# Attention in groups of two pairs of heads, with each pair's turned probabilities copied by one engine

## The diff under test

Steps are now taken two at a time. TensorE's order in a group is: scores, turn, scores, (filler), turn with half the rows; then output, (filler), queries of two pairs with the full array; then values. Scores get four banks. The bank of the queries is gone: the queries of two pairs go into the two turned banks, between two turns. Both turned banks of an odd pair are copied by ScalarE, those of an even pair by VectorE, each in one instruction of 1024 elements; the queries of two pairs are copied by one instruction on each of the two engines. Sums are inverted for two heads at once. Fillers use the bank of the attention (even steps) or one of the scores (odd steps); turns and values run one to two steps later, and PLAN and ENDING are re-arranged. The core of the diff:

```diff
-CUT = PAIRS + 2
+CUT = PAIRS + 4
...
-        scores = ctx.enter_context(nc.psum_tensor("scores", [P, SCORE_BANKS, RT, S], F32))
+        scores = ctx.enter_context(nc.psum_tensor("scores", [P, 4, RT, S], F32))
-        q_ps = ctx.enter_context(nc.psum_tensor("q_ps", [P, 2, S], F32))
...
+            def all_turned(n):
+                wait(pe, turned_taken[0], (n + 1) // 2)
+                wait(pe, turned_taken[1], n // 2)
...
             def pair_scores(seg, s):
-                wait(pe, exp_done, seg.pair(s) * 2 - heads_of_others(s))
+                wait(pe, exp_done, 2 * seg.pair(s) - 2)
+                if first_of_two(s):
+                    wait(pe, proj_taken, seg.taken(seg.plan.values(), s))
...
-            def queries(seg, s, bank=q_ps, free=None):
+            def queries(seg, s, start=None):
-                wait(pe, q_taken, seg.pair(s) if free is None else free)
+                bank = turned[:, s % 2] if start is None else start_q[start]
+                if start is None:
+                    all_turned(seg.pair(s) - LEAD - 1 - s % 2)
...
             def pair_turn(seg, s, j):
                 if j == 0:
-                    for taken in turned_taken:
-                        wait(pe, taken, seg.pair(s))
+                    all_turned(seg.pair(s))
+                    if not first_of_two(s):
+                        pe.wait_ge(q_taken, min(seg.pair(s) + 7, LAYERS * STEPS))
...
             def steps(seg, final=False):            # TensorE
-                for s in seg.steps:
-                    if had:
-                        pair_turn(seg, s - 1, 0)
-                        pair_turn(seg, s - 1, 1)
-                    pair_scores(seg, s + 1)
-                    if asked:
-                        queries(seg, s + LEAD)
-                    fill(seg, s)
-                    if first_of_two(s):
-                        if attended:
-                            output(seg, s - 4)
-                            output(seg, s - 3)
-                    else:
-                        if valued:
-                            pair_values(seg, s - 3)
-                            pair_values(seg, s - 2)
+                for s in seg.steps[::2]:
+                    pair_scores(seg, s)
+                    if early:
+                        pair_turn(seg, s - 3, 0)
+                        pair_turn(seg, s - 3, 1)
+                    pair_scores(seg, s + 1)
+                    fill(seg, s)
+                    if had:
+                        pair_turn(seg, s - 2, 0)
+                        pair_turn(seg, s - 2, 1)
+                    if attended:
+                        output(seg, s - 6)
+                        output(seg, s - 5)
+                    fill(seg, s + 1)
+                    if asked:
+                        queries(seg, s + LEAD)
+                        queries(seg, s + LEAD + 1)
+                    if valued:
+                        pair_values(seg, s - 4)
+                        pair_values(seg, s - 3)
...
             def take_turned(seg, s):                # ScalarE, odd pairs
-                nc.scalar.activation(probsT_half(seg.pair(s), 1), whole_half(1), ACT.Copy).then_inc(turned_taken[1], 1)
+                nc.scalar.activation(probsT_pair(seg.pair(s)), whole, ACT.Copy).then_inc(turned_taken[1], 1)
...
+                    if attended:                    # ScalarE, one group
+                        take_atts(seg, s - 6)
+                    if early:
+                        take_turned(seg, s - 3)
+                    evict(seg, s)
+                    exps(seg, s, 0)
+                    exps(seg, s, 1)
+                    evict(seg, s + 1)
+                    if asked:
+                        take_q(seg, s + LEAD)
+                    exps(seg, s + 1, 0)
+                    exps(seg, s + 1, 1)
...
             def take_turned(seg, s):                # VectorE, even pairs
-                nc.vector.tensor_copy(probsT_half(seg.pair(s), 0), whole_half(0)).then_inc(turned_taken[0], 1)
+                nc.vector.tensor_copy(probsT_pair(seg.pair(s)), whole).then_inc(turned_taken[0], 1)
...
-                nc.vector.reciprocal(row_inv[:, slot, :], row_sum[:, slot, :]).then_inc(inv_ready, 1)
+                heads = slice(seg.slot(s, 0), seg.slot(s, 0) + 2)
+                nc.vector.reciprocal(row_inv[:, heads, :], row_sum[:, heads, :]).then_inc(inv_ready, 1)
```

More of the change, by code:

```diff
@@ L78 @@
 WARM_RANGE = range(STEPS, STEPS + CUT)
-WARM = {STEPS + i: f for i, f in enumerate(
-    [("v", 0, 0), ("v", 0, 1), ("norm_self", 1, 0), ("v", 0, 2), ("v", 0, 3), ("v", 1, 0), ("v", 1, 1)])}
+WARM = {
+    64: ("v", 0, 0), 65: ("v", 0, 1), 66: ("norm_self", 1, 0), 67: ("v", 0, 2), 68: ("v", 0, 3), 69: ("v", 1, 0),
+    70: ("v", 1, 1), 71: ("norm_self", 2, 0), 72: ("v", 1, 2), 73: ("v", 1, 3),
+}
+assert set(WARM) <= set(WARM_RANGE)
 WARM_NORMS = {STEPS + 2: 2, STEPS + 5: 3}
 ENDING = (
[6 rows of a table removed]
[6 rows of a table added]
 )
 AT = {task: STEPS + i for i, task in enumerate(ENDING) if not task.isdigit()}
-LATE = {"fill up 2": ("mlp_up", 2, 1), "fill down 2": ("mlp_down", 2, 0), "norm 3": ("norm_mlp", 3, 0),
+LATE = {"up 2 1": ("mlp_up", 2, 1), "down 2": ("mlp_down", 2, 0), "norm 3": ("norm_mlp", 3, 0),
         "up 3 0": ("mlp_up", 3, 0), "up 3 1": ("mlp_up", 3, 1), "down 3": ("mlp_down", 3, 0)}
-LAST_RANGE = range(CUT, STEPS - 1)
-LAST = {s: f for s, f in PLAN.items() if s in LAST_RANGE and not next_layers(*f) and f not in LATE.values()}
+LAST_RANGE = range(CUT, STEPS)
+LAST = {s: f for s, f in PLAN.items() if s in LAST_RANGE and not next_layers(*f)}
 LAST.update(zip([s for s in LAST_RANGE if s > SELF + 1 and s not in LAST],
@@ L102, with turns_before @@
 LAST.update({AT[task]: f for task, f in LATE.items()})
-OUTS = {PAIRS * (b + 1) + 2 + (SELF if kind == "cross_out" else 0): (kind, b, 0)
+def turns_before(task):
+    return STEPS - 3 + len([n for n in range(STEPS - 3, STEPS) if AT["turn %d" % n] < AT[task]])
+OUTS = {PAIRS * (b + 1) + 4 + (SELF if kind == "cross_out" else 0): (kind, b, 0)
         for kind in ("self_out", "cross_out") for b in range(B)}
 NORMS = 3 * B
-SPLIT_V = 27
+SPLIT_V = 30
 SPLIT_QK = {34 + 3 * i: i for i in range(PAIRS)}
 SPLIT_UP = 22
-SCORE_BANKS = 3
-TURNED_SLOTS = 3
+SLOTS = 3
 def score_bank(s, j):
-    return (2 * (s % STEPS) + j) % SCORE_BANKS
+    return 2 * (s % 2) + j
 def first_of_two(s):
     return s % 2 == 0
-def heads_of_others(s):
-    return 0 if s % STEPS == 0 else 1
 class Segment:
@@ L141, in __init__ @@
         if plan is LAST:
-            self.residual_at[AT["bias 3"]] = self.residual_at.pop(STEPS + 2)
+            self.residual_at[AT["bias 3"]] = self.residual_at.pop(STEPS + 4)
         self.residual = [self.residual_at[s] for s in sorted(self.residual_at)]
@@ L151, in pair, with slot @@
         return self.layer * STEPS + s
+    def slot(self, s, j):
+        return 2 * (self.pair(s) % SLOTS) + j
     def step_of(self, f):
@@ L184, in rows_ready @@
             return f[1] + 1
-        if f[0] == "norm_self" and f[1] >= 2:
-            return self.norms_before - 3 + f[1]
+        if f[0] == "norm_self" and f[1] == B - 1:
+            return self.norms_before
         source = {"norm_cross": "self_out", "norm_mlp": "cross_out", "norm_self": "mlp_down"}[f[0]]
@@ L354, in decoder_kernel @@
             "p (j k r q) -> p j k r q", j=2, k=RT, r=RT)
[L355 to L357 removed]
+        probsT_pair = lambda n: probsT[:, 2 * (n % SLOTS):2 * (n % SLOTS) + 2, :, :].rearrange(
+            "p j k s -> p (j k s)").rearrange("p (m h q) -> p h m q", h=2, q=SD)
+        whole = turned[:, :, :, :].rearrange("p h a b -> p h (a b)").rearrange("p h (m q) -> p h m q", q=SD)
         pair_of_two = lambda s: slice((s % 2) * S, (s % 2 + 1) * S)
         flat = lambda a: a.rearrange("p a b -> p (a b)")
[L360 removed]
         def filler_bank(seg, f):
[L364 to L365 removed]
+            step = seg.step_of(f)
+            if seg.plan is LAST and step in AT.values():
+                return att[:, :] if f[1] == B - 1 else flat(turned[:, 1])
+            return att[:, :] if first_of_two(step) else flat(scores[:, 0])
         start_bank = flat(turned[:, 0])
[L368 to L370 removed]
+        start_q = [turned[:, 1], halves(att[:, :]), halves(out_ps[:, :]), turned[:, 0]]
+        e_a = [scores[:, 0], scores[:, 2], turned[:, 0], halves(out_ps[:, :])]
+        e_b = [scores[:, 1], scores[:, 3], turned[:, 1], halves(att[:, :])]
         x_loaded, consts_loaded = sem("x_loaded"), sem("consts_loaded")
@@ L511, in pair_scores @@
                                 mm.then_inc(scores_ready, 1)
-            def queries(seg, s, bank=q_ps, free=None):
+            def queries(seg, s, start=None):
                 layer_s = s % STEPS
                 cross, b, c = layer_s >= SELF, layer_s % SELF // PAIRS, layer_s % PAIRS
-                wait(pe, q_taken, seg.pair(s) if free is None else free)
-                if c == 0 and free is None:
```

(163 more changed lines are left out.)

203 lines of the change are left out of this document (73 added, 130 removed), and 12 rows, old and new, of the table ENDING.

## The computation

```python
def _mha(s, t, kv_w, q_w, o_w, o_b, mask):
    kv = s @ kv_w
    k, v = jnp.split(kv, 2, axis=-1)
    q = t @ q_w
    k, v, q = (_heads(k), _heads(v), _heads(q))
    scores = jnp.einsum('bhqd,bhkd->bhqk', q, k) * D ** (-0.5)
    scores = jnp.where(mask[:, None] == 0, jnp.float32(-1000000000.0), scores)
    attn = jax.nn.softmax(scores, axis=-1)
    o = jnp.einsum('bhqk,bhkd->bhqd', attn, v)
    return o.transpose(0, 2, 1, 3).reshape(t.shape[0], t.shape[1], H * D) @ o_w + o_b

def step(t, p):
    tn = _ln(t, norm_g, norm_b)
    t = _mha(tn, tn, skv, sq, sow, sob, tgt_mask) + t      # self-attention
    tn = _ln(t, norm_g, norm_b)
    t = _mha(src, tn, ckv, cq, cow, cob, src_mask) + t     # cross-attention
    tn = _ln(t, pg, pb)
    return t + (jax.nn.relu(tn @ w1 + b1) @ w2 + b2), None
```

## The kernel as it stood

| | |
|---|---|
| time, median of 3 runs | 1698.83 us (1696.94 to 1699.38) |
| the profiled execution | 1697.41 us, span 1695.6 us |
| TensorE busy (matmul; weight loads) | 1632.7 us (96%); 1323.6 us |
| VectorE / ScalarE / GpSimd busy | 1360.3 us (80%) / 1312.7 us (77%) / 1005.4 us (59%) |
| TensorE busy in 330 to 600 us of the span | 265.85 of 270 us |
| granted TensorE clock | 0.997 |

### Its profile

One profiled execution on the slowest core, in us unless ns is written; L12 is line 12 of the kernel. 1 busy time (PEld: TensorE's weight loads), 2 busy tenths in 40 slices (PEclk: granted clock), 3 DMA queues, 4 the chain that ended last, 5 costly groups with the idle time before them and its releaser, 6 DMA issues. The chain is left out here.

```text
span 1695.6 us, 51509 instructions
## 1 busy us (share of the span) xinstructions
PE 1632.7 (96%) x18680; PEld 1323.6 (78%) x18680; DVE 1360.3 (80%) x5447; ACT 1312.7 (77%) x4347; POOL 1005.4 (59%) x2083
## 2 busy tenths in 40 slices
PE   5999999999999999999999999999999999999986
PEld 4788778888777888787878778888877887877765
DVE  6988878888887788888888878888887788866745
ACT  5778887778887777887777887777787777787864
POOL 4556765546675556676555766555676555645533
PEclk9999999999999999999999999999999999999999
DMA  7100200100200010020010020010020000000000
GB/s 182 50 2 2 53 3 2 44 13 2 54 2 2 2 55 2 8 48 2 3 54 2 2 53 2 3 55 2 3 53 2 2 17 3 2 2 2 2 1 13
DMA packets 53769, 33.93 MB, mean 20 GB/s; under 512 B 21648, under 2 KB 50192, under 8 KB 53520
## 3 DMA queue, kind: packets, MB, share of 16 engines
q1 hardware_dynamic: 53520, 30.64, 6.8%
HBM read 30.11 MB, written 0.52 MB: 18 GB/s over the span
## 5 line engine op out<-in xcount | busy, mean ns | idle before, releaser
L1293 POOL TENSOR_SCALAR probs<-probs,row_inv 128x256 f32<-128x256 f32 x1536 | 713.1, 483 | 563.4 <-DVE row_inv L988 562.2
L813 ACT ACTIVATE probs<-scores,min_u 128x256 f32<-128x256 f32 x1536 | 713.1, 479 | 167.2 <-DVE min_u L978 166.5
L813 ACT ACTIVATION_READ_ACCUMULATOR probs<-scores,min_u 128x1 f32 x1536 | 323.3, 210 | 0.0
L978 DVE CUSTOM_DVE_ANT_0 scores<-scores,neg_self 128x256 f32<-128x256 f32 x768 | 302.3, 455 | 22.1 <-PE scores L508 16.8
L978 DVE CUSTOM_DVE_ANT_0 scores<-scores,neg_cross 128x256 f32<-128x256 f32 x768 | 302.5, 456 | 13.1 <-PE scores L508 10.3
L549 PEld LDWEIGHTS turned<-ident,probs 64*128 64x128 f32 x6144 | 224.7, 138 | 109.8 <-issue 84.7
L832 ACT ACTIVATE q_hi<-q_ps 128x512 fp32r<-128x512 f32 (+1 forms) x382 | 187.6, 491 | 126.7 <-PE q_ps L533 125.5
L549 PE MATMUL turned<-ident,probs 64*128 64x64 f32 x6144 | 274.8, 229 | 9.3 <-DVE v L1021 3.5
L993 DVE COPY probsT<-turned 128x512 f32<-128x512 f32 x384 | 262.0, 682 | 11.7 <-PE turned L549 11.0
L821 ACT ACTIVATE probsT<-turned 128x512 f32<-128x512 f32 x384 | 237.6, 619 | 25.9 <-PE turned L549 23.8
L999 DVE TENSOR_TENSOR q_lo<-q_ps,q_hi 128x512 fp32r<-128x512 f32 (+1 forms) x382 | 210.6, 551 | 56.8 <-ACT q_hi L832 55.6
(11 more groups left out here) (216 smaller groups left out, 3262.0 us busy)
## 6 DMA issues: line engine op xcount, KB each, us to landing
w_qkv<-in_sa_kv SPq DMA_DIRECT2D x12, 512.0 KB, 6.6
w_qkv<-in_sa_q SPq DMA_DIRECT2D x6, 512.0 KB, 5.2
w_o<-in_sa_ow SPq DMA_DIRECT2D x6, 512.0 KB, 4.0
cw<-in_ca_qT SPq DMA_DIRECT2D x6, 512.0 KB, 6.3
cw<-in_ca_ow SPq DMA_DIRECT2D x6, 512.0 KB, 7.0
cw<-in_ca_kvT SPq DMA_DIRECT2D x24, 128.0 KB, 4.6
w_up<-in_ff_w SPq DMA_DIRECT2D x6, 256.0 KB, 2.9
w_down<-in_ff_w SPq DMA_DIRECT2D x6, 256.0 KB, 3.2
```

The lines of the kernel that those rows point to most:

```text
L813: e = nc.scalar.activation(probs[:, slot, r, :], scores[:, score_bank(s, j), r, :], ACT.Exp, bias=min_u[:, slot, r:r + 1], scale=-1.0, acc ...
L978: d = nc.vector.tensor_tensor_reduce(out=scores[:, score_bank(s, j), r, :], in0=scores[:, score_bank(s, j), r, :], in1=neg_cross[:, b, :] ...
L1293: g = nc.gpsimd.tensor_scalar(probs[:, slot, r, :], probs[:, slot, r, :], row_inv[:, slot, r:r + 1], 1.0, ALU.mult, ALU.mult)
```

## Forecast, written ahead of the run

The prediction took TensorE, 96% busy, to bound the kernel: 1698.8 less 18 us of score-bank waits and 20 us of height changes, plus 18 us of new waits, about 1679 us, range 1650 to 1714.

## On the chip

Slower: a run takes 1.3% more time than it did.

The changed kernel takes 1718.88 us (median of 4 runs, 1718.38 to 1720.65) against 1697.88 us for the kernel before (median of 4 runs, three of them those given above): a ratio of 1.0127, 95% interval 1.0109 to 1.0144. It is 21 us slower. The forecast was 1679 us.

The account below looks back on a forecast made before the run.

Parts of the forecast that it names:

- waits for score banks: Scores on TensorE wait for a free bank, 17.8 us in 91 waits; with four score banks most was to go.
- changes between half and full height: TensorE's switches between half-height and full-height matmuls, 0.3 us each, to be saved in eleven groups of six layers: about 20 us.
- new ring of hand-overs: Transposes and queries sharing two banks, with ScalarE and VectorE copies between: near 8 us in self-attention, fitting with little to spare.
- term of 18 us for new waits: Charge for TensorE stalls when a copy in the shared-bank ring queues behind exponentials: 18 us.
- average group of 8.8 us: 192 groups in 1695.6 us average at most 8.8 us, the time the ring was to fit into.
- The forecast's own 1.02 us of copy: ScalarE's copy of 1024 elements in one instruction, about 1.02 us instead of 1.20, taken as off the path.
- the strongest way to the other side: Shared banks stall TensorE 0.35 us in every group, 67 us, giving about 1728 us; chance 0.24 for slower by over 0.2%.

## Afterwards

### Why the prediction was wrong

The forecast said that TensorE loses time between its matmuls, that waits for score banks (18 us) and changes between half and full height (20 us) would go, and that a new ring of hand-overs on two shared banks would cost 18 us: 1679 us. Measured: 1718.9 us, 21 us slower than before.

**The main cause** is the new waits for which 18 us were charged. Turns and queries share two banks after the change, and one engine empties both: 1.03 us on ScalarE, 1.23 us on VectorE. Where no filler stands in between, TensorE has only 0.82 us of scores, or 0.91 us of outputs, to do until the banks are free, and it lost 39.2 us at 66 places and 23.2 us at 49: 62 us. With copies of half the length (half of the turned probabilities left out) and order, engines and banks kept, the kernel took 1666.9 us, 52.0 us less than the changed kernel, and these waits fell by 51 us. With only ScalarE's copy at half length it took 1691.6 us, 27.3 us less: the waits behind ScalarE's copy fell by 28.1 us and those behind VectorE's stayed. With the copy made longer, in two instructions on the same engine, it took 1730.6 us, 11.8 us more. So the length of the copies more than accounts for the 21 us.

**The step that failed** is the term of 18 us for new waits: it measured 62 us, and some 14 more where a filler stands in between (so much sooner did these turns and queries come with the copies of half the length). The forecast compared the whole ring, near 8 us, with the average group of 8.8 us and found that it fits with little to spare. An average group is not a group that has to fit. Groups without a filler took 6.7 us with the short copies and 7.5 us in the changed kernel. And the ring is not the test: each hand-over has to fit the block of work that TensorE does meanwhile. The forecast's own 1.02 us of copy is longer than the 0.8 us of scores; with the signals (about 0.4 us in the trace after) the wait of 0.6 us follows. The forecast did name such stalls as the strongest way to the other side, at 0.35 us in every group, with a chance of 0.24 for any slower outcome. The 62 us are 0.33 us a group, but that agreement is in part luck: the stalls are not spread over all groups, they are 0.5 to 0.6 us each at 115 places.

**What was right**: the waits for score banks went. They were larger than the 17.8 us in the wait view: by the starts of the scores behind a turn, 0.630 us in the mean against a usual 0.52, about 40 us, and 0.470 us without a wait after. The changes of height were sized nearly right, as far as the split of a step into work and wait carries: without waits, four layers hold about 1010 us before and 1000 after, 15 us over six layers, where 20 was said. In a group without a filler the usual steps add up to about 6.7 us before and 6.45 after, some 0.2 us where 0.3 was said. The change to full height is in the trace of the kernel before: the first query starts 0.22 us after the last scores and the second 0.22 us after the first, where the steady step is 0.12. The Trainium skill, "TensorEngine Tiling (Array Packing)", section Key Properties, says that changing the tiling mode drains TensorE. The trace agrees in that such a change costs about 0.2 us; it doesn't show what the engine does in that time.

**Sum by the traces**: over four layers work fell by 10 us and waits rose by 25 (54 to 79), 15 in all, or 22 us in six layers. Of the waits, some 30 us for score banks went; 43 us at the two places came, 10 us more for the same copies behind fillers, 6 us at the first turns of a group, which wait for VectorE's copy of the queries, and 6 us that the forecast's ring didn't have, pieces of the MLP that come before GpSimd has split their rows. The rest, some 10 us less, is spread over many steps. The first self-attention stretch, with a pipeline longer by a group, costs about 5 us more than the later ones, and the end is 5.1 us shorter.

**What the experiments left open**: when both engines copied half of each pair in the new order, with the whole attention computed, the kernel took 1708.3 and 1709.9 us, still above the kernel before. The first had ScalarE's half queued behind exponentials; in the second the groups without a filler fell from 7.5 to 6.8 us, but a filler then waited for exponentials that had been pushed back. So the two banks are tied to both engines' queues, not only to the copy's length, and whether the new order can beat the old one with complete copies isn't shown. With the one-engine copies put into the old order, one of them moved ahead of the masking, the kernel took 1865.1 us; length and place were not separated there.

### What to carry to other kernels

Where one buffer is handed around, compare each hand-over (signal, place in the queue, copy) with the work that the waiting engine has in that very interval, and do it for the leanest group, not for the average. A wider instruction saves its fixed cost on the engine that issues it and delays the first moment at which the next user may start. Here the change took 36 us of ScalarE's and 59 us of VectorE's busy time away, and neither engine was the limit; the delay was paid wherever no other work covered it. The Trainium skill, "Perfetto Trace Analysis", section Optimizing Scalar/DVE Operations, says that if these engines aren't saturated but cause bubbles on others, breaking up instructions may let work finish sooner. Here it depended on how: one copy broken into two halves, one after the other on the same engine, made the kernel 11.8 us slower; the halves on two engines at the same time made it 9.0 to 10.6 us faster than the changed kernel, about half of the loss.

### What was not expected of the hardware

Two copies of 512 elements, one behind the other on one engine, cost the next user only about 0.06 us more than one copy of 1024, although a single copy of 512 takes 0.60 us on ScalarE and 0.69 on VectorE and one of 1024 takes 1.03 and 1.23: the turn came at 1.47 instead of 1.41 us, the queries at 1.45 instead of 1.39. In the trace the second copy starts 0.10 us (ScalarE) and 0.08 us (VectorE) before the first one ends. By the two lengths the cost on top of the elements is about 0.17 and 0.15 us, so more than half of it overlaps with the next copy on the same engine.
